# Loads of u and x in one piece each, and one output store for the looped sections, in a graph layer with dropout and layer norm

**Profiler page.** The page is one execution under the profiler, slowest core; times in us unless marked ns, Lnnn a source line. Parts: engine busy times, 40 slices in busy tenths (PEclk is TensorE's granted clock), DMA queues, the critical chain, the costliest instruction groups (busy, mean ns, idle before and its releaser), DMA issues.

```text
span 651.8 us, 5512 instructions
## 1 busy us (share of the span) xinstructions
PE 486.0 (75%) x2390; PEld 162.4 (25%) x2390; DVE 38.8 (6%) x42; ACT 31.4 (5%) x46; POOL 0.7 (0%) x6
## 2 busy tenths in 40 slices
PE   0497777776787777777787677877778767787787
PEld 0122222222221222222232122222223222232256
DVE  4900000000000000000000000000000000000001
ACT  0000001000020001000010000100001000010001
POOL 0000000000000000000000000000000000000000
PEclk9999999999999999999999999999999999999999
DMA  8999999999999999999999999999999999999996
GB/s 340 429 427 428 429 426 428 430 426 430 428 425 431 428 427 430 428 428 430 425 430 429 426 431 427 428 430 425 429 431 426 428 430 425 428 426 426 426 423 259
DMA packets 22615, 274.84 MB, mean 422 GB/s; under 512 B 2768, under 2 KB 3152, under 8 KB 5712
## 3 DMA queue, kind: packets, MB, share of 16 engines
q1 hardware_dynamic: 21168, 272.64, 98.6%
q10 hardware_dynamic: 1440, 2.10, 0.9%
HBM read 272.63 MB, written 2.10 MB: 421 GB/s over the span
## 4 chain that ended last, share of the span: by engine, by line
DMA 85%; PE 12%; DVE 2%; SPq 1%; issue 0%; ACT 0%
DMA adj_ring<-adj_tiles 70%; PE acc L154 11%; DMA adj_ring<-adj_wide 9%; DMA adj_ring<-adj_single 4%; DMA xc<-x 2%; PE acc L176 1%; DVE xd L312 1%; DVE xd_sum L310 1%; SPq L117 0%; SPq L118 0%; DVE xd L306 0%; PE z L184 0%; SPq L125 0%; DVE xd L303 0%; PE z L191 0%
## 5 line engine op out<-in xcount | busy, mean ns | idle before, releaser
L154 PE MATMUL acc<-adj_ring,xd 128*64 128x512 f32 (+1 forms) x2048 | 452.5, 586 | 145.5 <-DMA adj_ring<-adj_tiles 109.8
L154 PEld LDWEIGHTS acc<-adj_ring,xd 128*64 128x64 f32 x2048 | 137.0, 137 | 453.5 <-issue 246.0
L281 DVE TENSOR_REDUCE sq_sum<-sq 128x8 f32<-128x512 f32 (+1 forms) x8 | 5.4, 669 | 583.1 <-ACT sq L243 583.1
L241 ACT COPY aggT<-acc 128x512 f32<-128x512 f32 (+1 forms) x8 | 4.6, 573 | 524.7 <-PE acc L154 524.7
L162 PE MATMUL z<-xc,ident 128*128 (+1 forms) x16 | 8.8, 629 | 11.0 <-DMA adj_ring<-adj_tiles 10.1
L176 PE MATMUL acc<-adj_ring,xd 128*64 128x128 f32 x248 | 14.9, 275 | 1.4 <-DMA adj_ring<-adj_single 1.3
L176 PEld LDWEIGHTS acc<-adj_ring,xd 128*64 128x64 f32 x248 | 13.4, 137 | 3.1 <-DMA adj_ring<-adj_single 2.9
L168 PE MATMUL z<-ident,aggT 128*128 128x128 f32 x62 | 9.0, 288 | 4.8 <-ACT aggT L241 4.8
L241 ACT ACT_TABLE_LOAD x7 | 9.0, 1283 | 68.0 <-DMA out<-y 66.9
L168 PEld LDWEIGHTS z<-ident,aggT 128*128 128x128 f32 x62 | 7.5, 191 | 11.1 <-ACT aggT L241 11.0
L246 ACT ACT_TABLE_LOAD x7 | 9.0, 1283 | 0.1
(11 more groups left out here) (20 smaller groups left out, 8.9 us busy)
## 6 DMA issues: line engine op xcount, KB each, us to landing
adj_ring<-adj_tiles SPq DMA_DIRECT2D x112, 2048.0 KB, 35.3
adj_ring<-adj_wide SPq DMA_DIRECT2D x16, 1536.0 KB, 27.3
adj_ring<-adj_single SPq DMA_DIRECT2D x2, 1536.0 KB, 26.7
xd<-u SPq DMA_DIRECT2D x4, 512.0 KB, 7.1
xc<-x SPq DMA_DIRECT2D x4, 512.0 KB, 7.8
out<-y ACTq DMA_DIRECT2D x7, 256.0 KB, 9.6
adj_ring<-adj_single SPq DMA_DIRECT2D x1, 1152.0 KB, 24.5
adj_ring<-adj_single SPq DMA_DIRECT2D x1, 1024.0 KB, 25.4
```

The costliest lines, as they stand in the source:

```text
L154: last = nc.tensor.matmul(acc[h * D:(h + 1) * D, 0:width], xd[:, first + b, :], adj_ring[:, slot, col:col + width], start=(first + b == 0) ...
L241: nc.scalar.copy(aggT[:, 0:width], acc[:, 0:width]).then_inc(acc_copied, 1)
L281: nc.vector.tensor_reduce(sq_sum[:, 0:cb], sq[:, 0:cb], AX.X, ALU.add).then_inc(sq_summed, 1)
```

**Timings so far.**

| what | value |
|---|---|
| profiled execution, its own time | 653.61 us |
| its span | 651.8 us |
| TensorE matmul busy | 486.0 us (75%) |
| VectorE busy | 38.8 us (6%) |
| ScalarE busy | 31.4 us (5%) |
| DMA, mean over the span | 422 GB/s |
| chain that ended last: DMA, TensorE, VectorE | 85%, 12%, 2% |
| store of a looped section, issue to landing | 9.6 us (256 KB) |

**Reference program.**

```python
# x, u: 8192 x 64 float32; adj: 8192 x 8192 float32
keep = (u >= 0.1).astype(x.dtype)
x_drop = x * keep / (1.0 - 0.1)
h = x + jnp.matmul(adj, x_drop)
m = jnp.mean(h, axis=-1, keepdims=True)
v = jnp.var(h, axis=-1, keepdims=True)
out = (h - m) / jnp.sqrt(v + 1e-5)
```

**Modification.** u and x are each loaded by one transfer instead of four, and the mask and the multiply each run once over all 64 rows of a partition. The normalised rows of a section are written into `xc`, over the x that the section has used, instead of into `y`. The loop has no store and no wait for one; behind it one store carries the seven looped sections, and the wide section has a store of its own as before.

```diff
-            for i in range(XPARTS):
-                part = slice(i * XB * D, (i + 1) * XB * D)
-                sp.dma_start(xd_flat[:, part], u_rows[:, part]).then_inc(x_loaded[i], 16)
-                sp.dma_start(xc_flat[:, part], x_rows[:, part]).then_inc(x_loaded[i], 16)
+            sp.dma_start(xd_flat[:, :], u_rows[:, :]).then_inc(u_loaded, 16)
+            sp.dma_start(xc_flat[:, :], x_rows[:, :]).then_inc(x_loaded, 16)
...
-            act.wait_ge(z_begin, section + 2)
-            act.dma_start(out_rows[:, bass.ds(row0 * D, cb * D)],
-                          y[:, 0:cb].rearrange("p b d -> p (b d)")).then_inc(out_stored, 16)
...
             with act.Fori(0, LOOPED) as g:
-                act_section(act, g, (g + 1) * TILES, g * CB, HALF)
-
-                act.wait_ge(out_stored, (g + 1) * 16)
-            act_section(act, LOOPED, CHUNKS * TILES, WIDE_ROW0, WIDE)
+                act_section(act, g, (g + 1) * TILES, HALF)
+
+            act.wait_ge(z_begin, LOOPED + 1)
+            act.dma_start(out_rows[:, 0:WIDE_ROW0 * D], xc_flat[:, 0:WIDE_ROW0 * D]).then_inc(out_stored, 16)
+            act_section(act, LOOPED, CHUNKS * TILES, WIDE)
+            act.wait_ge(z_begin, LOOPED + 2)
+            act.dma_start(out_rows[:, WIDE_ROW0 * D:SINGLE_ROW[0] * D],
+                          xc_flat[:, WIDE_ROW0 * D:SINGLE_ROW[0] * D]).then_inc(wide_stored, 16)
...
-            nc.vector.tensor_tensor(y[:, 0:cb], z[:, 0:cb * D].rearrange("p (b d) -> p b d", d=D),
+
+            nc.vector.tensor_tensor(xc_flat[:, bass.ds(row0 * D, cb * D)].rearrange("p (b d) -> p b d", d=D),
+                                    z[:, 0:cb * D].rearrange("p (b d) -> p b d", d=D),
                                     rstd[:, 0:cb].unsqueeze(2).to_broadcast([P, cb, D]),
                                     ALU.mult).then_inc(z_begin, 1)
...
-            for i in range(XPARTS):
-                part = slice(i * XB * D, (i + 1) * XB * D)
-                dve.wait_ge(x_loaded[i], 32)
-                nc.vector.tensor_scalar(xd_flat[:, part], xd_flat[:, part], P_DROP, 1.0 / (1.0 - P_DROP),
-                                        ALU.is_ge, ALU.mult).then_inc(mask_ready, 1)
-                dve.wait_ge(mask_ready, i + 1)
-                nc.vector.tensor_tensor(xd_flat[:, part], xc_flat[:, part], xd_flat[:, part],
-                                        ALU.mult).then_inc(dropped, 1)
-
-            dve.wait_ge(dropped, XPARTS)
+            dve.wait_ge(u_loaded, 16)
+            nc.vector.tensor_scalar(xd_flat[:, :], xd_flat[:, :], P_DROP, 1.0 / (1.0 - P_DROP),
+                                    ALU.is_ge, ALU.mult).then_inc(mask_ready, 1)
+            dve.wait_ge(mask_ready, 1)
+            dve.wait_ge(x_loaded, 16)
+            nc.vector.tensor_tensor(xd_flat[:, :], xc_flat[:, :], xd_flat[:, :], ALU.mult).then_inc(dropped, 1)
+
+            dve.wait_ge(dropped, 1)
```

More of the change, by code:

```diff
@@ L29 @@
 LOADS = [LOOPED * TILES + TILES, LOOPED * TILES + TILES + len(SINGLE_LOADS[0])]
-XPARTS = 4
-XB = ROWS // XPARTS
 P_DROP = 0.1
@@ L70, in build @@
         rstd = sb("rstd", [P, CB])
-        y = sb("y", [P, CB, D])
         aggT1 = [sb(f"aggT1_{i}", [P, P]) for i in range(2)]
@@ L81, in build @@
         z1 = [bank(f"z1_{i}") for i in range(2)]
-        x_loaded = [sem(f"x_loaded{i}") for i in range(XPARTS)]
+        u_loaded = sem("u_loaded")
+        x_loaded = sem("x_loaded")
         adj_loaded = [sem(f"adj_loaded{i}") for i in range(SLOTS)]
@@ L108, in build @@
         out_stored = sem("out_stored")
+        wide_stored = sem("wide_stored")
         last_stored = sem("last_stored")
@@ L236, in _, with act_section @@
             last.then_inc(z1_ready, 1)
-        def act_section(act, section, loads, row0, width):
+        def act_section(act, section, loads, width):
             cb = 2 * width // P
@@ L268, in _, with dve_section @@
             with act.Fori(0, LOOPED) as g:
-                act_section(act, g, (g + 1) * TILES, g * CB, HALF)
-                act.wait_ge(out_stored, (g + 1) * 16)
-            act_section(act, LOOPED, CHUNKS * TILES, WIDE_ROW0, WIDE)
+                act_section(act, g, (g + 1) * TILES, HALF)
[5 more added lines that the diff above has]
+                          xc_flat[:, WIDE_ROW0 * D:SINGLE_ROW[0] * D]).then_inc(wide_stored, 16)
             for i in range(2):
                 act_single(act, i, LOADS[i] + len(SINGLE_LOADS[i]) - DIRECT[i])
-            act.wait_ge(out_stored, CHUNKS * 16)
+            act.wait_ge(out_stored, 16)
+            act.wait_ge(wide_stored, 16)
             act.wait_ge(last_stored, 32)
-        def dve_section(dve, section, width):
+        def dve_section(dve, section, row0, width):
             cb = 2 * width // P
@@ L318, in _ @@
             with dve.Fori(0, LOOPED) as g:
-                dve_section(dve, g, HALF)
-            dve_section(dve, LOOPED, WIDE)
+                dve_section(dve, g, g * CB, HALF)
+            dve_section(dve, LOOPED, WIDE_ROW0, WIDE)
             for i in range(2):
```

**Predicted.** The adjacency stream was taken to bound the kernel; 653.9 less 0.6 us for the head, with 0 for stores and TensorE's later start, gave 653.3 us. Forecast 653.2 us, 8 times in 10 within 652.0 to 654.3 us.

**Outcome.** New time over old: 0.9987, so close to no change.

The changed kernel took 652.89 us (median of 22 runs, 652.75 to 653.24), the kernel before 653.76 us in the same comparison: a ratio of 0.9987, with an interval of 0.9981 to 0.9993, or 0.87 us faster. The profiled execution took 653.24 us, the longest of the 22, and its span is 651.5 us. The profiled execution of the kernel before took 653.61 us, so the two profiles show only 0.37 us of the gain; further down stands where the rest went.

A forecast was written before the change was run, and what follows sets the result against it.

The forecast's parts named there:

- The head: Start of the kernel: two long loads with the ring loads close behind should fill the stream sooner, 0.6 us gained.
- the shortfall from 2 to 4 us: Head: engines moved 213 and 225 GB/s against 431 in 20 to 30 us, about 0.43 MB short, 1.0 us.
- Nothing for the stores: Loop and wide section: merged stores still move 1.84 MB, about 4.3 us of the stream; counted 0.
- TensorE's later start: After the head: unoverlapped mask multiply starts TensorE some 3 us later, near 28.6 us; queued ring loads make it cost 0.
- The way to slower: Wide section: large store takes half the DMA engines for some 9 us, about 655.5 us; slower by over 0.2%: 0.11.

**Why the prediction held, and where its reasons were off.**

**The cause.** The changed kernel took 652.89 us against 653.76 us, 0.87 us less, and 653.2 us had been forecast, most likely no change beyond 0.2%. (The sum behind it, 653.9 less 0.6 us, gives 653.3 us.) The main cause is the way in which u and x are loaded: in one piece each, their loads have no slow stretch. With the loads and the mask of the change alone the kernel took 652.81 us, with the stores alone 653.81 us, and the kernel before 653.77 us beside both. The mask in one piece does not bring the gain by itself: with it, and u and x in eight loads of every fourth partition, the kernel took 653.92 us. The kernel is a stream of loads that never stops, and the change let the stream move about 0.3 MB more in its first 16 us: the first ring tiles that TensorE had to wait for came 0.64 us earlier in the profiled executions, and from there to the end the chain of waits is ring loads with one tile's matmuls between them.

**The head was the right place, the microseconds were wrong.** The prediction took the shortfall from 2 to 4 us, 213 and 225 GB/s, counted it as 1.0 us, and put down 0.6 us of it to eight loads issued one after another. That stretch is start-up and stayed: 98 and 262 GB/s after the change, and by 5 us the two kernels had moved the same to within 0.01 MB (from the packets, each spread over its time). What went away is a stretch that the prediction did not look at, from about 5.5 to 7.5 us. From 6 to 7 us the kernel before (first line; the last columns are the DMA share and GB/s) moved 258 GB/s with the DMA engines shown as 93% busy, the changed kernel (second line) 442:

```profile
6.00:7.00 1.00, 0.00 (x0) 0.00 (x0) 0.66 (x1) 0.00 (x0) 0.00 (x0) 1.00 0.93 258
6.00:7.00 1.00, 0.00 (x0) 0.00 (x0) 0.00 (x0) 0.00 (x0) 0.00 (x0) 1.00 1.03 442
```

So it is partly luck that 0.6 us lay near the measured 0.87 us (0.46 to 1.24 us by the interval): the head paid, but not by what the 0.6 us was worked out from.

Of the 0.31 MB by which the changed kernel is ahead at 16 us, if each packet's bytes are spread evenly over the time that it took, 0.22 MB (0.5 us) comes from 5.0 to 7.5 us. Most of the rest comes of a higher steady rate: 419 GB/s on average from 8 to 13 us with packets of 4,096 bytes, 431 with 16,384. The lengths of single packets point the same way: one of 4,096 bytes took 159 ns, four of them 636 ns, one of 16,384 bytes 611 ns (medians).

**What makes the slow stretch is only narrowed down.** It is not the issue of the ring loads by itself: with these held back until u, loaded in one piece, had landed, the kernel took 652.73 us, the whole gain, and the rate did not dip while they were issued. Whether their issue and loads in short pieces make it together was not tested. Nor does it go in step with the number of loads: with four loads of half rows, 8,192 bytes each, the kernel took 652.72 us, again all of it. With four loads too, but of rows in two pieces of 4,096 bytes, it took 655.08 us and moved 246 GB/s from 4 to 6 us, with VectorE idle; so VectorE's mask on the first quarter, which in the kernel before ran in the slow stretch, is not needed for one. So short pieces bring a slow stretch where long ones have none; but those pieces were also apart from one another, unlike those of the kernel before. With eight loads of 16,384-byte rows from every fourth partition there was a milder slow stretch (360 GB/s from 6 to 8 us) and 653.92 us, so short pieces are not the only way into it. What the engines wait for in it stays open.

The Trainium skill, page "DMA: Bandwidth & Descriptors", section "Rules for kernel authors", asks for 128 partitions and at least 1 MiB in a DMA for the most bandwidth. Loads of 1 MiB and of 2 MiB did equally well here (652.72 and 652.81 us) and loads of 512 KiB worse (653.77 us), which agrees; the loads of 1 MiB in pieces of 4,096 bytes (655.08 us) show that its rule is not enough.

**Nothing for the stores: right.** The prediction said that seven stores cost their bytes, that one store costs the same bytes, and counted 0. With the stores alone 653.81 us against 653.77 us, and with seven short stores behind the loop instead of a long one 653.80 us. The timelines show both sides of the account: 0.53 to 0.60 us won at each of six stores left out of the loop, 3.15 us given back in the wide section. The single packets promised more: in the records 2,048 bytes took 84 ns and 14,336 bytes 535 ns, where seven short ones are 588 ns, or 0.4 us over all stores on 16 engines. That did not show in the medians, though the interval of some 0.6 us to either side could hide it; so the length of a single packet may not be its cost to the stream, which is not shown either way.

**TensorE's later start is free: right.** It was to start 3 us later at 28.6 us and to free the first slot at 34 us, with the ring's queue full until about 52 us. It started at 27.23 us, since x landed earlier and the whole multiply took 4.43 us, not 4.9; the first slot came free at 33.27 us; and the stream ran on at 433 GB/s from 20 to 30 us and at 426 to 433 GB/s in each 10 us from there to 60 us.

**The way to slower came about, and cost nothing at the end.** The strongest way in which the change could lose was the large store taking half of the DMA engines, with TensorE idle, slow to restart and late with the ring slots, 655.5 us. In the changed kernel's timeline TensorE idles for 4.02 us in the wide section and then needs 10.63 us for three tiles, against 2.80 us for one at the full clock:

```profile
579.23 2.80 PE L151 MATMUL acc<-adj_ring,xd 128*64 128x384 f32 x16 [1.19 <-DMA adj_ring<-adj_wide]
586.05 10.63 PE L151 MATMUL acc<-adj_ring,xd 128*64 128x384 f32 x48 [4.02 <-DMA adj_ring<-adj_wide]
597.12 2.80 PE L151 MATMUL acc<-adj_ring,xd 128*64 128x384 f32 x16 [0.44 <-DMA adj_ring<-adj_wide]
```

The table by stretch shows the granted clock ahead of the DMA share (the first line is a part of the second):

```profile
585.00:586.00 1.00, 0.00 (x0) 0.00 (x0) 0.00 (x0) 0.00 (x0) 0.00 (x0) 0.50 1.04 442
580.00:588.00 8.00, 3.98 (x20) 1.41 (x18) 0.00 (x0) 0.00 (x0) 0.00 (x0) 0.79 1.00 427
588.00:600.00 12.00, 11.48 (x60) 4.44 (x56) 0.00 (x0) 0.00 (x0) 0.00 (x0) 0.86 1.01 424
600.00:620.00 20.00, 14.76 (x86) 5.69 (x88) 0.00 (x0) 0.00 (x0) 0.00 (x0) 1.00 1.01 427
```

The clock fell to 1.2 GHz (0.50 of 2.4 GHz) while TensorE was still idle, and was full again before 600 us, with means of 0.79 and 0.86 over the two stretches; the three tiles took 2.2 us more than at full clock. But the DMA went on at 424 to 427 GB/s, presumably since enough loads were queued to carry it over, and from 600 us on TensorE waited for loads as before. So the idle time cost nothing that shows: with the stores alone, where TensorE idled for 4.05 us, the kernel took 653.81 us, and with seven short stores in the large one's place, where its waits stayed near 1.5 us, 653.80 us.

**What to carry to other kernels.**

In a kernel that its loads keep busy from start to end, look for stretches in which the DMA engines are shown as busy but move less than the steady rate, at the head above all; here the first loads in halves or whole rows instead of quarters were worth 0.9 us. Merging the stores or moving them did not shorten the stream by anything that shows; their bytes stayed the same. To price parts of a change that are smaller than the spread of single profiles, time the parts alone, and follow how far the same tile is ahead from stage to stage.

**What the runs showed of the hardware.**

- Loads of 32 neighbouring partitions moved 197 GB/s (6 to 10 us), loads of every fourth partition 360 to 426 GB/s and loads of all 128 partitions 418 to 442 GB/s (stretches of 2 us from 4 to 12 us), with 16,384 bytes in a packet each time and the DMA engines shown as busy in all of them, at 0.94 to 1.07. The busy share does not tell a fast load from a slow one.
- With one store of 1,792 KB on ScalarE's queue in the midst of the stream, landed 12.1 us after its issue, TensorE was idle for 4.02 us at a stretch; seven stores of 256 KB in its place kept the waits of TensorE near 1.5 us, at the same time of the whole.
- A single profiled execution can lie 0.35 us off the median (653.24 against 652.89 us), here with one tile that came 0.53 us late. Before two spans are compared, such a tile has to be looked for.
